# Reordering the dense tile, its turn and half of the mix in a graph-layer loop

**Profile.** How to read it: one execution, slowest core, us unless ns; L and a number is a source line. 1 busy time by engine, 2 the same in 40 slices (tenths; PEclk the granted TensorE clock), 3 DMA queues, 4 the chain that set the end, 5 groups by cost and what they waited for, 6 DMA issues and landing times. The chain is left out here.

```text
span 6334.0 us, 117735 instructions
## 1 busy us (share of the span) xinstructions
PE 4834.2 (76%) x26233; PEld 3062.8 (48%) x26234; DVE 2356.5 (37%) x7290; ACT 903.9 (14%) x2478; POOL 3666.5 (58%) x3615
## 2 busy tenths in 40 slices
PE   1402488888688888688886888868888777999998
PEld 0201344444344444344443444434444456888887
DVE  5834744444533334333334333343333531010012
ACT  1610000000200002000002000020000232222222
POOL 2888866666477775677775777757777323000014
PEclk9995588888699998799996999969999888999999
DMA  6383355555466665666665666656666541111113
GB/s 227 0 73 10 32 168 162 164 160 164 146 186 186 193 186 157 187 187 192 186 181 165 185 193 186 193 155 189 191 186 192 170 153 55 61 48 61 50 51 96
DMA packets 461895, 906.96 MB, mean 143 GB/s; under 512 B 157570, under 2 KB 284319, under 8 KB 449263
## 3 DMA queue, kind: packets, MB, share of 16 engines
q0 software_dynamic: 250192, 627.20, 37.2%
q1 hardware_dynamic: 157758, 147.03, 7.8%
q10 hardware_dynamic: 53856, 131.73, 6.3%
HBM read 779.74 MB, written 125.94 MB: 143 GB/s over the span
## 5 line engine op out<-in xcount | busy, mean ns | idle before, releaser
L1056 POOL DMA_INDIRECT sets<-rows,index x2960 | 2799.5, 946 | 1136.4 <-issue 875.9
L1505 PE MATMUL bank<-sets,row_out 128*128 x3280 | 1248.9, 413 | 620.3 <-SPq L1008 460.6
L1554 PE MATMUL bank<-resid,arena 128*128 128x512 bf16 x3920 | 1309.4, 380 | 0.0
L1556 PE MATMUL bank<-sets,arena 128*128 128x256 bf16 x3920 | 1069.5, 273 | 0.0
L1237 DVE TENSOR_SCALAR row_out<-arena,neg_base 128x128 bf16 x2640 | 730.5, 340 | 631.8 <-issue 501.9
L1506 PE MATMUL bank<-sets,row_out 128*128 x3280 | 963.2, 294 | 0.0
L1505 PEld LDWEIGHTS bank<-sets,row_out 128*128 x3280 | 338.8, 103 | 1052.9 <-issue 817.9
L376 POOL DMA_INDIRECT dense<-one,sets x320 | 540.7, 1690 | 200.1 <-issue 96.6
L2032 PE MATMUL bank<-sets,arena 128*128 128x256 f32 x2480 | 639.1, 385 | 18.5 <-ACT arena L2048 14.6
L1554 PEld LDWEIGHTS bank<-resid,arena 128*128 128x128 bf16 x3920 | 384.3, 98 | 514.2 <-issue 104.0
L1085 ACT ACTIVATE index<-arena x740 | 152.2, 206 | 3223.1 <-PE bank L1506 2190.6
(11 more groups left out here) (334 smaller groups left out, 4471.9 us busy)
## 6 DMA issues: line engine op xcount, KB each, us to landing
arena<-dense ACTq DMA_DIRECT2D x80, 1184.0 KB
sets<-rows,index POOLq DMA_INDIRECT x2960
arena<-dense ACTq DMA_DIRECT2D x81, 384.0 KB
rows<-resid SPq DMA_DIRECT2D x60, 512.0 KB, 3.0
expert_out<-arena SPq DMA_DIRECT2D x109, 256.0 KB, 3.3
dense<-feat_t SPq DMA_DIRECT2D x16, 1568.2 KB, 45.8
rows<-sets SPq DMA_DIRECT2D x60, 256.0 KB, 3.4
arena<-expert_in SPq DMA_DIRECT2D x54, 256.0 KB, 2.7
```

Source lines behind the costliest of these rows:

```text
L1056: pool.indirect_dma_start(got0_words[:, j, 0:W0 // 2] if first else got[:, j, :], None, rows0 if first else rows, bass.IndirectOffsetOnAxi ...
L1505: pe.matmul(to, ones, rows_here[:, ds(from_here + j * wide, 2 * D)], start=start, stop=False)
L1554: pe.matmul(bank[:, 5, 0:2 * D], dense_in_sb[:, u * P:(u + 1) * P], high_parts[:, u, :], start=u == 0, stop=False)
L1556: mm = pe.matmul(bank[:, 5, D:2 * D], dense_in_sb[:, u * P:(u + 1) * P], low_parts[:, u, :], start=False, stop=u == NT - 1)
```

**Timings so far.**

| what | value |
|---|---|
| time, median of 3 (range) | 6342.04 us (6338.17 to 6352.21) |
| the profiled execution: time, span | 6335.69 us, 6334.0 us |
| TensorE matmul busy | 4834.2 us (76%) |
| GpSimd busy | 3666.5 us (58%) |
| VectorE busy | 2356.5 us (37%) |
| ScalarE busy | 903.9 us (14%) |
| row gathers on GpSimd, L1056 | 2960, 946 ns each, mostly 0.30 us apart |
| ScalarE idle ahead of the ReLU, L1100, for the mix's last matmul, L1584 | 915.4 us in 85 times |
| mean granted TensorE clock | 0.909 |

**Reference program.**

```python
for l in range(N_LAYERS):
    edge_fea = jnp.concatenate([edge_attr[:, 3:] @ ew1[l], edge_attr[:, 0:3] @ ew2[l]], axis=-1)
    msg = norm[:, None] * (h[row] + edge_fea)
    agg = jax.ops.segment_sum(msg, col, num_segments=n)
    h = jax.nn.relu(jnp.concatenate([h, agg], axis=1) @ mlp_w[l] + mlp_b[l])
    mu = h.mean(axis=0); var = h.var(axis=0)
    h = (h - mu) * jax.lax.rsqrt(var + BN_EPS) * bn_g[l] + bn_b[l]
    if l != N_LAYERS - 1:
        h = jax.nn.relu(h)
```

**Patch.** On VectorE, in every step but a layer's first, `take` of the previous step's dense tile (bank 5) stands ahead of the boundary group's one-hots instead of behind them. On TensorE, the `turn` of that tile stands ahead of the boundary group instead of in portion one; the mix's first half comes at tile 4 of portion one instead of tile 7, and its second half at the start of portion three (tile 24) instead of at tile 10 of portion one. ScalarE's and GpSimd's programs are as they were.

```diff
                         with dve.Fori(0, n):
                             ones(neg_base[:, ds(i * 3, 1)])
+                        if not head:
+                            take(i * 3 - 1, 5)
                         ones(neg_base[:, ds(i * 3, 1)], base_b[:, ds(i, 1)])
                         if not head:
-                            take(i * 3 - 1, 5)
                             place(i * 3 - 1, 2)
...
                         if head:
                             made()
+                        else:
+                            turn(i * 3 - 1)
                         pe.wait_ge(sum_taken, l * NT + i * 3 + (2 if first else 1))
                         gated(pe)
                         edges_zero(4, 2 * AP3)
                         group(0, bank[:, 7, 0:AP3], True)
                         pe.wait_ge(sum_taken, l * NT + i * 3 + 2)
                         gated(pe)
-                        dense_sums(i, 0, () if head else {0: lambda: turn(i * 3 - 1), 7: lambda: mix_h(i * 3 - 3, 3, 0),
-                                                          10: lambda: mix_h(i * 3 - 3, 3, 1)})
+                        dense_sums(i, 0, () if head else {4: lambda: mix_h(i * 3 - 3, 3, 0)})
                         n = steps_of(i, 2)
                         with pe.Fori(0, n):
                             group(1, bank[:, 4, 0:AP3])
                         dense_sums(i, 1, {12: lambda: turn(i * 3)})
                         group(1, bank[:, 4, 0:AP3])
-                        dense_sums(i, 2)
+                        dense_sums(i, 2, () if head else {24: lambda: mix_h(i * 3 - 3, 3, 1)})
```

**Estimate beforehand.** GpSimd's row gathers, 36 a step at 1.25 us, 45.0 us, were taken to set the pace, waiting on ScalarE's index. Growth of 7.5 us in 75 steps, 560 us, gave 6900 us, range 6740 to 7000.

**After the run.** New time over old: 1.0949, so slower.

The changed kernel takes 6943.68 us (6938.46 to 6958.02, 8 runs) where the kernel before took 6343.41 us (8 runs): a ratio of 1.0949, with a 95% interval of 1.0937 to 1.0962. It is 9.5% slower. The spans of the profiled executions differ by 6947.7 - 6334.0 = 613.7 us.

What follows compares the result with a forecast made beforehand.

Steps and rivals of the forecast that it cites:

- The path: Mix's second half, ScalarE's ReLU, next index, GpSimd's gather: one chain, 4.4 us from mix end to gather, slack nearly nil.
- The shift: On TensorE, the mix's end moves behind portion two and its closing group, 8.6 us later; ReLU, index and gather follow.
- The growth of a step: Each of 15 steps in each of 5 layers grows by about 7.5 us.
- the forecast of 560 us: Whole loss over all layers: 75 steps x 7.5 us = 560 us, giving 6900 us.
- the slack of about 1 us: In a step's chain to the gather, at most about 1 us of the 8.6 us delay was slack.
- the sum: A step's reckoning: mix end 8.6 us later, at most about 1 us slack, so about 7.5 us growth, 75 times.
- What the change removes: On TensorE the turn, about 0.3 us, goes into a wait; VectorE places the dense tile earlier.
- The strongest way to the other side: Indices already issued absorb the ReLU's lateness; gathers' stalls of about 0.9 us a step go, near 6275 us; faster: chance 0.03.

**Why the prediction was right, and where its sizes were off.**

The main cause: the second half of the mix ends later on TensorE, ScalarE's ReLU waits for it, and behind the ReLU, in ScalarE's program order, stands the first gather index of the next step. GpSimd's idle time for that index grew from 260.5 to 876.6 us, 616 us of a span that grew by 614 us. With the same late mix, but the ReLU moved one step later on ScalarE so that the next indices go ahead of it, the kernel took 6335.0 us where the change took 6943.7 us. With the half mix alone moved and nothing else changed, it took 7072.9 us.

- The path. The prediction said that the mix's end, the ReLU, the index and the gather form one chain with next to no slack. In the changed kernel they do: in one step of its trace, the mix ends at 3147.86, the ReLU starts at 3148.11, the index at 3151.06, the gather at 3152.07, 4.2 us in all. In the kernel before, the prediction's reading of this chain was off by a little. There one ReLU starts at 2881.36, but the index behind it was let go by a group on TensorE:

```profile
2884.54 0.21 ACT L1085 ACTIVATE index<-arena  x1 [2.12 <-PE bank L1506]
```

It is so behind the first 14 ReLUs of every later layer, where the index starts about 3.17 us behind the ReLU's start. Where the ReLU alone holds it, as in the changed kernel, that distance is 2.8 to 3.0 us. The two paths were thus 0.2 to 0.4 us apart, and the late mix made the ReLU the longer one. The page "Trainium Architecture — The Big Picture" of the Trainium skill, section Inside one NeuronCore, says that each engine has its own instruction stream and that engines meet only through semaphores. The trace agrees: after the ReLU of the changed kernel three indices start within 1.2 us of each other, held till then by nothing but their place behind it.

- The shift. The prediction had the mix's end move by 8.6 us, behind two groups, portion two and its closing group. In the steps of the later layers whose boundary group (the gathered rows that the first two tiles share) ran at TensorE's higher clock throughout, the distance from the start of that group to the mix's end went from 13.3 to 21.8 us, by 8.5 us; with the ReLU a step later it was 21.8 us as well. With the half mix put only behind the two groups, at tile 13 of portion two, the distance was 16.9 us, a shift of 3.6 us, and the kernel took 6537.4 us: its steps in the later layers were 3.2 us longer than before.
- The growth of a step, forecast at 7.5 us in all 75 steps (15 in each of 5 layers), is the term that was mis-sized, in two directions. In the four later layers a step went from 46.0 to 55.1 us, by 9.1 us; in the first from 53.5 to 59.1 us, by 5.6 us. 60 x 9.1 + 15 x 5.6 = 630 us, of which the last two ReLUs of each layer, which come closer together than before, give back some 20 us. That the forecast of 560 us came near the measured 600 us is thus in part luck: one error made up for some of the other. Why the first layer's steps grew by less was not run.
- Two things make the 9.1 us of the later layers. The first is the slack of about 1 us that the sum took off the shift: the gathers take 45.0 us of a step and the shortest steps before were 45.0 to 45.2 us long, so there was no such slack, only the little between the two paths. The second is TensorE's clock, which the sum did not have. At 2.4 GHz throughout, the boundary group takes 2.8 us. In the kernel before it took 2.8 us in 32 of 59 steps of the later layers and 4.0 to 4.8 us in the others, 3.5 us in the mean, and its steps of about 45.1 us are the first kind, those of 46.7 us and more the second, but for one. In the changed kernel it took 4.4 us in the mean, and stayed at 2.8 us in 4 of 58 steps. An estimate from these figures, with 0.2 us for the two paths, is 8.5 - 0.2 + 0.9 = 9.2 us. The granted clock of the kernel before and of the changed one, each over two steps, shows it too (the two figures ahead of the last two are GpSimd's busy time and the clock):

```profile
2839.50:2885.80 46.30, 39.82 (x208) 22.04 (x207) 16.64 (x57) 2.91 (x11) 33.62 (x37) 0.96 0.63 191
2885.80:2931.00 45.20, 38.70 (x211) 21.70 (x210) 16.38 (x57) 2.90 (x11) 34.18 (x37) 1.00 0.63 186
```

```profile
3098.00:3152.70 54.70, 43.47 (x212) 22.92 (x211) 16.84 (x57) 2.90 (x11) 34.02 (x37) 0.88 0.54 159
3152.70:3207.30 54.60, 43.35 (x210) 22.91 (x209) 16.91 (x57) 2.90 (x11) 33.99 (x37) 0.87 0.54 159
```

- What the change removes, put at 0.3 us a step, was right in the later layers and too low in the first. With the half mix put back at tile 10, the earlier take and turn and the first half at tile 4 made the kernel 46 us faster than before, 6301.9 against 6348.0 us: 0.3 us a step in the later layers and 1.4 us in the first.
- The strongest way to the other side, that indices already issued would cover the late ReLU, did not happen: three slots of the ring of four groups were free, as the three indices in a row show, but nothing could fill them.

**What to carry to other kernels.**

Work that is moved on one engine moves all that stands in program order behind its consumer on another engine: follow the mix to the ReLU, and the ReLU to what its engine does next. A ring of buffers gives slack only as long as the engine that refills it is not waiting for something else. Before moving work to a later place, look for the engine that waits for it now: here ScalarE waited 915.4 us for the mix while it was busy for 14% of the span, and that wait stood in front of the pacing engine's next order.

**What the runs showed of the hardware.**

Around waits of a few us TensorE ran part of its work at the lower of its two clock levels. In one step of the changed kernel it waited 5.09 us in front of one group, and the pairs of matmuls of 512 and 256 columns behind that wait started 0.64 us apart: 768 columns at 1.2 GHz. Behind a wait of 2.14 us the first three pairs started 0.33 us apart, 2.4 GHz, and the clock fell in the fourth. Behind one of 2.39 us the boundary group began with four pairs 0.64 us apart and ended with pairs 0.33 us apart. The length of the last wait alone does not tell the level: in the later layers of the kernel before, waits of 1.5 to 3.5 us stood ahead of the boundary groups that ran at 2.4 GHz throughout, and waits of 2.1 to 3.2 us ahead of those in which the clock was lower for a part. With more waiting in every step, the mean granted clock of the execution fell from 0.909 to 0.864 of full speed, and the boundary group took 4.4 us in the mean instead of 3.5 us: the late index cost some of TensorE's own time as well. The page "TensorE: Matmul & The Clock Gate" of the Trainium skill, Part 1, says that the array has only these two rates and that the lower one is the default, which activity lifts. The two distances, 0.64 and 0.33 us, agree with the two rates.
